# A graph network's blocks end with a barrier by semaphores alone, without GpSimd's drain

## What was changed

Every `Block()` of the program becomes `Block(no_gpsimd_drain=True)`. [...] The six places are the same edit:

```diff
--- before.py
+++ after.py
@@ -222,7 +222,7 @@
-        block = pa.enter_context(nc.Block())
+        block = pa.enter_context(nc.Block(no_gpsimd_drain=True))
@@ -707,7 +707,7 @@
-        block = c.enter_context(nc.Block())
+        block = c.enter_context(nc.Block(no_gpsimd_drain=True))
@@ -1154,7 +1154,7 @@
-    with nc.Block() as block:
+    with nc.Block(no_gpsimd_drain=True) as block:
```

## The computation

```python
def spline_conv(x, row, col, basis, idx, W, b):
    z = jnp.einsum('ni,kio->nko', x, W).reshape(N * K, Fout)
    gathered = z[col[:, None] * K + idx]
    msg = jnp.einsum('es,eso->eo', basis, gathered)
    out = jax.ops.segment_sum(msg, row, num_segments=N)
    deg = jax.ops.segment_sum(jnp.ones_like(msg[:, 0]), row, num_segments=N)
    return out / jnp.maximum(deg, 1.0)[:, None] + b
...
    h = jnp.ones((N, 1), x.dtype)
    h = jax.nn.elu(spline_conv(h, row, col, basis, idx, stn1_w, stn1_b))
    h = jax.nn.elu(spline_conv(h, row, col, basis, idx, stn2_w, stn2_b))
    h = jax.nn.elu(h @ stn3_w + stn3_b)
    t = h @ stn4_w + stn4_b
    new_pseudo = jnp.clip(pseudo + t[col] - t[row], 0.0, 1.0)
    basis2, idx2 = spline_basis(new_pseudo)
    return spline_conv(x, row, col, basis2, idx2, conv_w, conv_b)
```

## The kernel as it stood

| quantity | value |
|---|---|
| median of 3 runs | 3061.0 us (3060.9 to 3066.17) |
| the profiled execution's own time | 3066.24 us |
| its span in the profile | 3064.5 us |
| TensorE busy | 2085.1 us (68%) |
| GpSimd busy | 2076.4 us (68%) |
| VectorE busy | 1868.8 us (61%) |
| ScalarE busy | 1185.9 us (39%) |
| granted TensorE clock, mean | 0.777 |

### Profiler output for the unedited kernel

One profiled execution on the slowest core, in us unless ns is written; L12 is line 12 of the kernel. 1 busy time (PEld: TensorE's weight loads), 2 busy tenths in 40 slices (PEclk: granted clock), 3 DMA queues, 4 the chain that ended last, 5 costly groups with the idle time before them and its releaser, 6 DMA issues. The chain is left out here.

```text
span 3064.5 us, 71889 instructions
## 1 busy us (share of the span) xinstructions
PE 2085.1 (68%) x24833; PEld 1725.0 (56%) x24833; DVE 1868.8 (61%) x5327; ACT 1185.9 (39%) x1896; POOL 2076.4 (68%) x2135
## 2 busy tenths in 40 slices
PE   4566555555554057387787877777777678899886
PEld 4556544555554034265665655665655557787775
DVE  8888767777774048355454445554455477677675
ACT  3444333433432045133233333223332255666564
POOL 1777777777777733477777777777777537777772
PEclk9555555555555569699999988999999879999998
DMA  2000000000000020222221222222222222222221
GB/s 101 4 3 3 3 3 3 3 3 3 3 3 3 3 52 0 58 48 56 55 55 49 56 53 49 56 55 49 55 47 55 53 32 30 29 26 30 29 30 18
DMA packets 217163, 97.16 MB, mean 32 GB/s; under 512 B 194238, under 2 KB 197668, under 8 KB 216736
## 3 DMA queue, kind: packets, MB, share of 16 engines
q0 software_dynamic: 63904, 47.85, 8.5%
q1 hardware_dynamic: 152824, 44.10, 6.3%
q10 hardware_dynamic: 260, 2.56, 0.2%
HBM read 69.77 MB, written 24.97 MB: 31 GB/s over the span
## 5 line engine op out<-in xcount | busy, mean ns | idle before, releaser
L275 POOL DMA_INDIRECT slots<-record,slot_i x784 | 759.8, 969 | 305.5 <-issue 246.3
L1633 POOL DMA_INDIRECT feattwo<-table,index x800 | 757.0, 946 | 257.8 <-issue 237.9
L1523 PE MATMUL agg_pstwo<-aparttwo,basistwo 128*125 128x256 f32 x1600 | 445.0, 440 | 219.0 <-DVE aparttwo L1352 127.3
L1523 PEld LDWEIGHTS agg_pstwo<-aparttwo,basistwo 128*125 128x125 f32 x1600 | 343.0, 221 | 317.0 <-issue 254.3
L1890 POOL DMA_INDIRECT t_far<-t_nodes,t_index x296 | 360.8, 1219 | 90.2 <-issue 90.2
L535 PE MATMUL lookup<-places,hot_t 128*128 128x75 f32 x1568 | 343.2, 407 | 108.5 <-ACT hot_t L601 108.5
L1352 DVE TENSOR_TENSOR aparttwo<-feattwo,factorstwo 128x1024 f32<-128x1024 f32 x200 | 243.3, 1216 | 270.0 <-DMA feattwo<-table,index 269.8
L535 PEld LDWEIGHTS lookup<-places,hot_t 128*128 128x128 f32 x1568 | 325.6, 315 | 130.8 <-issue 130.8
L1441 ACT COPY aggtwo<-agg_pstwo 125x1024 f32<-125x1024 f32 x200 | 202.4, 1012 | 485.8 <-PE agg_pstwo L1523 485.8
L1541 PE MATMUL rows_pstwo<-aggtwo,wttwo 125*64 125x64 f32 x9728 | 294.8, 222 | 50.6 <-ACT aggtwo L1447 18.6
L1541 PEld LDWEIGHTS rows_pstwo<-aggtwo,wttwo 125*64 125x64 f32 x9728 | 289.4, 138 | 68.2 <-issue 67.8
(11 more groups left out here) (325 smaller groups left out, 3632.8 us busy)
## 6 DMA issues: line engine op xcount, KB each, us to landing
feattwo<-table,index POOLq DMA_INDIRECT x800, 2.4
x_slots<-x_part SPq DMA_DIRECT2D x25, 512.0 KB
apart<-x_slots SPq DMA_DIRECT2D x400, 32.0 KB
slots<-record,slot_i POOLq DMA_INDIRECT x784, 2.1
slots<-zeros SPq DMA_DIRECT2D x1, 5544.0 KB, 22.3
t_far<-t_nodes,t_index POOLq DMA_INDIRECT x296
apart_o<-x_slots SPq DMA_DIRECT2D x208, 8.0 KB
rec<-slots SPq DMA_DIRECT2D x12, 224.0 KB, 2.5
```

Of the source, the lines that this page charges most:

```text
L275: pool.indirect_dma_start(slots, bass.IndirectOffsetOnAxis(ap=slot_i[:, u, j:j + 1], axis=0), record[:, u, j, :], None).then_inc(sent[u], 16)
L1523: last = nc.tensor.matmul(agg_ps[:K, at, j * NQ * F:(j + 1) * NQ * F], basis[:, i % 2, j, :], apart[:, i % 2, j].rearrange("p q f -> p (q ...
L1633: pool.indirect_dma_start(feat[:, h.feat, j, :], None, table, bass.IndirectOffsetOnAxis(ap=index[:, h.feat, j:j + 1], axis=0)).then_inc(ca ...
```

## On the chip

The edit hardly moved the run time (-0.22%).

| | before | after |
|---|---|---|
| median, 12 runs each | 3061.6 us (3056.32 to 3066.17) | 3054.83 us (3051.65 to 3057.24) |
| profiled execution: own time, span | 3066.24, 3064.5 us | 3052.21, 3050.4 us |
| granted TensorE clock, mean | 0.777 | 0.775 |
| TensorE, GpSimd, VectorE, ScalarE busy | 2085.1, 2076.4, 1868.8, 1185.9 us | 2076.9, 2075.7, 1869.1, 1187.1 us |

The ratio is 0.9978 with a 95% interval of 0.9969 to 0.9987, so the change made the kernel faster by 0.22%, 6.8 us by the medians. By the interval it is 4.0 to 9.5 us (3061.6 times 0.0013 and 0.0031).

The account below looks back on a forecast made before the run. The 9.47 us gap at the placement's end was taken as 8.4 us landing, 0.32 us barrier and 0.8 us drain; with weight on values between, about 2 us gain gave 3059.0 us, range 3052.0 to 3064.0.

Parts of the forecast that it names:

- The boundary that counts: End of the edge placement: only there is GpSimd last, with a 9.47 us gap; other boundaries give next to nothing.
- The size: In the placement-end gap of 9.47 us, 0.8 us left for the drain; about 2 us gain in all held more likely.
- The value it set aside: Placement's end: with 2.1 us landing and 0.32 us barrier, the drain is 7.1 us and the kernel takes 3053.9 us.
- the 0.32 us put down for the barrier: Part of the placement-end gap: whole barrier's cost, taken from VectorE at the end of the last convolution.
- The 8.4 us: Scatter landing at the placement's end, taken from eighth gather's issue to its reader's start at the second convolution's start.
- The way to end slower: Later stages: earlier start shifts TensorE's throttle grants, 3067.5 us at worst; slower by over 0.2% had chance 0.04.

## Looking back

### Why the prediction was right, and where it was wrong

The main cause: GpSimd's drain after the 784 scatters of the placement held back the next block for 7.72 us beyond what the scatters' landing and the barrier need. GpSimd's gap between its last scatter and the next block went from 9.47 to 1.75 us. With the drain left out at this one barrier the kernel was faster by a ratio of 0.9973 (0.9959 to 0.9986); with it left out at the other five alone the ratio was 0.9994 (0.9985 to 1.0003).

- **The boundary that counts.** The prediction said that only the placement's end has GpSimd as last engine, and that the other boundaries give next to nothing. Right. Before the next block starts at the second convolution's end, GpSimd has been idle for 21.6 to 24.0 us in all eight kernels, longer than the 9.2 us that the drain was seen to take after the scatters. From ScalarE's last copy to GpSimd's next instruction it is 4.05 to 4.41 us there, with the drain or without.
- **The size.** This step failed. The prediction held it more likely that the landing of the scatters took 8.4 of the 9.47 us, left 0.8 us for the drain and forecast a gain of about 2 us in all. The gap shrank by 7.72 us, and the kernel by 6.8 us. The value it set aside, 7.1 us and 3053.9 us from the 2.1 us landing of the profile's page, was close: 3054.83 us was measured. Even that one took the landing too long: the 2.1 us count from a scatter's issue and the gap from its end, 0.96 us later, so only 1.1 us of landing lie in the gap. From the landing to the next block it was in turn 0.6 us and not the 0.32 us put down for the barrier.
- **Why it went wrong.** The 8.4 us came from another place: the wait of VectorE for the first eight gathers of the second convolution. For the 800 gathers of this kind the page of the kernel before has a median of 2.4 us from issue to landing. At the start ScalarE has just issued a 2000 KB load of weights:

```profile
feattwo<-table,index POOLq DMA_INDIRECT x800, 2.4
...
1260.21 0.57 ACTq L1421 DMA_DIRECT2D wttwo<-in_L_gnn_stn_w  x1
```

  The transfers view of the kernel before, from 1261 to 1281 us (packets, MB, share of the 16 DMA engines):

```profile
q0 software_dynamic: 431, 0.67, 27.7%
q10 hardware_dynamic: 130, 2.05, 27.0%
```

  The queue q10, the weights, moves 2.05 MB in the same 20 us in which GpSimd's queue q0 moves 0.67 MB, with 27.0% and 27.7% of the time of the same 16 DMA engines. That the weights made those gathers late was not tested by a run. For the placement's end the same view of the kernel before, from 1070.5 to 1079 us, would have been enough:

```profile
DMA packets 0, 0.00 MB, mean 0 GB/s; under 512 B 0, under 2 KB 0, under 8 KB 0
```

  Not one packet moves in these 8.5 us of the gap, so the moving of data cannot fill them.
- **What the drain does.** The prediction held landing and drain for two waits that overlap, the landing the longer. They do overlap in the kernel before, but the drain is the longer. With 7.06 us of memsets put between the last scatter and the drain, the gap behind them stayed at 9.47 us, though the scatters had landed by then: by the page's 2.1 us at about 1071.0, ahead of the last memset's end at 1076.90. In that run the drain is time on GpSimd that starts when GpSimd reaches it. With no indirect transfer since the drain before, it cost nothing that could be seen (0.29 us from GpSimd's last memset to the next block), and behind 64 gathers the same stretch took 5.55 us.
- **Range and chances.** The time lies within the range of 3052.0 to 3064.0 us, 4.2 us under the 3059.0 us forecast. The range held it because it reached past the value that had been set aside, and not because the sum behind the forecast was right. "Within 0.2%" had 0.77 of the chances and "faster by over 0.2%" 0.19; the measured ratio is 0.9978, just beyond 0.2% on the faster side, with an interval that holds both sides of it.
- **The clock.** The way to end slower, a shift of TensorE's granted clock by the earlier start, did not show. The stage of the first convolution took 175.35 us before at a granted clock of 0.81, 171.6 us after at 0.83, and 171.2 us at 0.84 with the placement's drain kept and the other five left out, where it started at the same time as before. With every drain kept and work added elsewhere it took 171.0 to 172.6 us. So single executions vary by several us here, and a part of the 14.1 us between the two profiled spans, against 6.8 us between the medians, is this.

### What to carry to other kernels

In these kernels GpSimd's drain at a barrier cost time only where GpSimd was the last engine to arrive and had issued many indirect transfers since the last drain: 9.2 us after 784 scatters and 5.3 us after 64 gathers, against 0.1 us after one. In another kernel, look for a boundary where its last indirect transfer is the last work of all. There, count the packets in the gap: here 8.5 us of a 9.47 us gap held none, and they were the drain and not the landing. See also that the transfers' own semaphores guard the data, as `sent` does here: without the drain the next block's first load was still issued at 1071.40, after the scatters' landing at about 1070.8. At the end of the second convolution, where GpSimd had been idle for 21.60 us in the kernel after, longer than those 9.2 us, leaving the drain out gave nothing: 4.36 us from ScalarE's last copy to GpSimd's memset, 4.07 before.

### What the runs showed of the hardware

- The drain took 9.2 us after 784 indirect scatters (9.47 us less the 0.29 us of a barrier alone). The 9.47 us are the same in all six traces of kernels that keep this drain, also where 7.06 us of memsets lie between the last scatter and the drain.
- It took longer after more transfers, but not in proportion: 0.1 us after one gather, 5.3 us after 64 gathers, 9.2 us after 784 scatters, each over the 0.29 us of none, and the first two from one trace each.
- Behind 784 scatters it did not shrink while GpSimd did other work: the 7.06 us of memsets ahead of it took nothing off the 9.47 us.
- Where the engines were on time, a barrier of all engines by itself took 0.3 to 0.4 us: 0.29 us from GpSimd's last memset to the next block's first load where no indirect transfer had been issued since the drain before, and 0.32 to 0.40 us of VectorE's wait at the end of the last convolution. That wait was 0.32 or 0.33 us in the six traces that keep the drain there and 0.39 and 0.40 us in the two that leave it out, so it is not the drain that this barrier costs. At the end of the second convolution the next block began 3.5 to 3.8 us after ScalarE's last copy in the kernels before and after and in the two with a part of the change; that gap does not come from the drain, and what fills it was not looked into.
